# Four fused convolution and feed-forward layers: product G as two half sums in two steps, halves added by ScalarE and VectorE, products reordered, B loaded early

### What does this kernel compute?

```python
# _layer: weight = SCALE * w * s[sample, input channel], divided by its norm (demod)
#   same: conv, 3 taps | upsample: transposed conv, stride 2, then blur | downsample: blur, then conv, stride 2
TYPES = ('same', 'upsample', 'same', 'downsample')
for i, typ in enumerate(TYPES):
    out = _layer(out, style, weights[i], biases[i], mod_w[i], mod_b[i], typ)

x = x + _L0_ffn_ref(_L0_cond_ref(x, cond_512, ...), ...)   # fp8-quantised 1024x1024 product
x = x + _L1_ffn_ref(_L1_cond_ref(x, cond_512, ...), ...)   # product + top-2 of 16 experts, rank 64
x = x + _L2_ffn_ref(_L2_cond_ref(x, cond_512, ...), ...)   # product + sparsemax over 8 experts, rank 16
x = x + _L3_ffn_ref(_L3_cond_ref(x, cond_512, ...), ...)   # low-rank gated unit, 2752 wide
```

### What was edited?

G is no longer five shifts of K = 128 with 256 columns each. The combined rows of the upsampling weights are cut so that two matmuls, at shifts 0 and 2, make two half sums that lie on opposite halves of the partitions, 64 columns apart, in banks 5 and 6. ScalarE copies each half across to the other partitions into `g_f`, VectorE adds the sums in PSUM to it, then ScalarE and VectorE split the result into its two parts. The scale `s_u` moves from G to U. A has 64 zero columns on each side in its high part.

On TensorE, G of the next pair now stands between the halves of the main product, transposes between the halves of conv0, and A (of the pair after next) behind conv0. G waits for the output addition of the pair before, since it uses the banks of the feed-forward product; the feed-forward product and the edge product wait for the sum. In the expert stage of layer 1 the first six of eight blocks of B are loaded in the convolution phase, all eight have buffers of their own, and the first product waits for each block by itself instead of for all.

```diff
-        As = sb2("a", [P, 2, 4 * C])
+        As = [sb("a_hi", [P, 2, 6 * C], F32R), sb("a_lo", [P, 2, 4 * C], F32R)]
+        g_f = sb("g_f", [P, 2, HALF])
...
             def edges_p():
                 pe.wait_ge(ue_ready, n)
+                pe.wait_ge(g_summed, g0 + 1)
...
             def weights_a(p):
                 pe.wait_ge(zl_ready, 2 * (g0 + p) + 2)
-                wait_pos(pe, gl_ready, 2 * (g0 + p) - 1)
+                wait_pos(pe, al_ready, 2 * (g0 + p))
...
             def weights_g(p):
+                pe.wait_ge(al_ready, 2 * (g0 + p) + 2)
+                if with_ffn and not (isinstance(p, int) and p < 2):
+                    pe.wait_ge(xo_ready, r0 + p - 1)
                 for h in range(2):
-                    if h == 0:
-                        pe.wait_ge(al_ready, 2 * (g0 + p) + 2)
-                    else:
-                        pe.wait_ge(ul_ready, 2 * (g0 + p) + 1)
-                    bank = 2 if h == 0 else 0
                     k = 0
-                    for e in range(-2, 3):
-                        at = (2 - e) * C
-                        for ws, ms in PASSES:
-                            mm = nc.tensor.matmul(ps[:, bank, at:at + 4 * C],
-                                                  c_part[ws][:, UT + at:UT + at + P], As[ms][:, h, :],
-                                                  start=(k == 0), stop=(k == 14), skip_group_check=True)
+                    for ws, ms in PASSES:
+                        for b in (0, 2):
+                            weights = c_part[ws][:, UT + (b + 1) * C:UT + (b + 3) * C]
+                            if k < 2:
+                                out, moving = ps[:, 5 + h, (b + b // 2) * C:(b + b // 2 + 5) * C], \
+                                    As[0][:, h, b // 2 * C:(b // 2 + 5) * C]
+                            else:
+                                out = ps[:, 5 + h, (b + 1) * C:(b + 5) * C]
+                                moving = As[1][:, h, :] if ms else As[0][:, h, C:5 * C]
+                            mm = nc.tensor.matmul(out, weights, moving, start=(k == 0), stop=(k == 5),
+                                                  skip_group_check=True)
                             k += 1
                     mm.then_inc(g_done, 1)
...
-            def ffn(p):
+            def ffn(p, ahead):
                 pe.wait_ge(hl_ready, g0 + p + 1)
+                if with_ffn and ahead:
+                    pe.wait_ge(g_summed, g0 + p + 2)
...
+                main_half(p, 0)
                 if ahead:
-                    weights_a(p + 1)
-                if layer == 3 and not first:
+                    weights_g(p + 1)
+                if layer == 3:
                     transpose_p(p - 1)
-                main(p)
+                main_half(p, 1)
                 if ahead:
-                    conv0(p + 1)
+                    conv0_half(p + 1, 0)
                 transpose_h(p)
                 if ahead:
-                    weights_g(p + 1)
+                    conv0_half(p + 1, 1)
+                if ahead > 1:
+                    weights_a(p + 2)
                 if layer > 0:
-                    ffn(p)
+                    ffn(p, ahead)
...
+            def cross_g(p):
+                act.wait_ge(g_done, 2 * (g0 + p) + 2)
+                wait_pos(act, gl_ready, g0 + p)
+                nc.scalar.activation(g_f[0:C, :, C:HALF], ps[C:P, 5:7, 0:TAPS7], ACT.Copy).then_inc(g_crossed, 1)
+                nc.scalar.activation(g_f[C:P, :, 0:TAPS7], ps[0:C, 5:7, C:HALF], ACT.Copy).then_inc(g_crossed, 1)
+
+            def split_g(p):
+                act.wait_ge(g_summed, g0 + p + 1)
+                nc.scalar.activation(Gs[0][:, :, :], g_f[:, :, :], ACT.Copy).then_inc(gh_ready, 1)
...
-                read_h(p)
+                read_h(p, 0)
+                if ahead:
+                    cross_g(p + 1)
+                if layer == 3:
+                    tail_p(p - 1)
+                read_h(p, 1)
                 if ahead:
-                    read_u(p + 1)
+                    if layer == 0:
+                        split_g(p + 1)
+                    read_u(p + 1, 0)
                 split_h(p)
                 if ahead:
-                    read_g(p + 1)
+                    read_u(p + 1, 1)
+                    if layer > 0:
+                        split_g(p + 1)
...
+            def sum_g(p):
+                dve.wait_ge(g_crossed, 2 * (g0 + p) + 2)
+                v.tensor_tensor(g_f[:, :, :], ps[:, 5:7, :], g_f[:, :, :], ALU.add).then_inc(g_summed, 1)
+
+            def split_g(p):
+                dve.wait_ge(gh_ready, g0 + p + 1)
+                v.tensor_tensor(Gs[1][:, :, :], g_f[:, :, :], Gs[0][:, :, :].bitcast(F32),
+                                ALU.subtract).then_inc(gl_ready, 1)
...
                 if ahead:
-                    read_u(p + 1)
+                    sum_g(p + 1)
+                    if layer == 0:
+                        split_g(p + 1)
+                if layer == 3:
+                    tail_p(p - 1)
+                if ahead:
+                    read_u(p + 1, 0)
                 split_h(p)
                 if ahead:
-                    read_g(p + 1)
+                    read_u(p + 1, 1)
+                    if layer > 0:
+                        split_g(p + 1)
...
-            for k in range(KB):
-                if k >= 2:
-                    sp.wait_ge(b_lo, k - 1)
-                sp.dma_start(stage[:, k % 2, :], b_dram[k]).then_inc(loaded[k % 2], 16)
+            for k in range(AHEAD, KB):
+                sp.dma_start(raw(k), b_dram[k]).then_inc(loaded[k - AHEAD], 16)
...
                 for k in range(KB):
+                    if isinstance(p, int) and p == 0:
+                        pe.wait_ge(b_lo, k + 1)
...
-            pe.wait_ge(b_lo, KB)
```

More of the change, by code:

```diff
@@ L59 @@
 CW = 19 * P
+TAPS7 = 7 * C
 XW, UW, PW = 10, 8, 6
@@ L150 @@
 SLOTS = 4
+AHEAD = 6
 def load_planes(sp, xin, x_loaded, x_src, p):
@@ L198, in program @@
                     keep_sb("res", [P, NP, R1], F32)
+                    keep_sb("b_raw", [P, AHEAD, L], F32)
                 if layer == 3:
@@ L536, in conv_phase @@
         else:
-            stage = sb("stage", [P, SLOTS, KB * SMALL[2] if layer == 2 else L])
+            stage = kept["b_raw"] if layer == 1 else sb("stage", [P, SLOTS, KB * SMALL[2] if layer == 2 else L])
         if with_ffn:
@@ L576, in sb2_early @@
                 return [sb_early(name + "_hi", shape, F32R), sb_early(name + "_lo", shape, F32R)]
-            xe_f = sb_early("xe_f", [P, NP, 3, XW])
+            with ExitStack() as first:
+                XEs = [first.enter_context(nc.sbuf_tensor(lay + n, [P, NP, 3, XW], F32R)) for n in ("xe_hi", "xe_lo")]
+                xe_f = first.enter_context(nc.sbuf_tensor(lay + "xe_f", [P, NP, 3, XW], F32))
+            PEs = sb2_early("pe", [P, 2, NP * 3 * (PW + 1)])
+            UEs = sb2_early("ue", [P, NP * 3, UW])
             ue_f = sb_early("ue_f", [P, NP, 3 * UW])
@@ L582, in conv_phase @@
             bias_n = sb_early("bias_n", [P, L]) if with_ffn else None
[L583 to L586, removed]
         hs = sb("hs", [P, 2, HALF])
@@ L589, in conv_phase @@
             hsp = sb2("h", [P, KB, P])
+            VEs = [t[:, :, :].rearrange("p k m -> p (k m)")[:, 0:B * 27] for t in hsp]
+        else:
+            VEs = [t[:, :] for t in sb2("ve", [P, B * 27])]
         if with_ffn:
@@ L636, in conv_phase @@
         g_done, gh_ready, gl_ready = sem("g_done"), sem("gh_ready"), sem("gl_ready")
+        g_crossed, g_summed = sem("g_crossed"), sem("g_summed")
         m_done, hs_ready, hs_patched = sem("m_done"), sem("hs_ready"), sem("hs_patched")
@@ L762, in _ @@
             over_pairs(sp, iteration)
+            if layer == 1:
+                for k in range(len(chunks) - SLOTS, len(chunks)):
+                    wait_lo(sp, k)
+                for k in range(AHEAD):
+                    sp.dma_start(kept["b_raw"][:, k, :],
+                                 d["ffn1_b"][k * P:(k + 1) * P, :]).then_inc(sem("e_b_ahead"), 16)
             if layer == 2:
@@ L827, in conv0, with conv0_half @@
                 for h in range(2):
[L828 to L831, removed]
-                        for ws, ms in PASSES:
[L833 to L836, removed]
+                    conv0_half(p, h)
+            def conv0_half(p, h):
+                pe.wait_ge(xl_ready, 2 * (g0 + p) + h + 1)
+                wait_pos(pe, ul_ready, 2 * (g0 + p))
+                k = 0
+                for t in range(2):
+                    for ws, ms in PASSES:
+                        mm = nc.tensor.matmul(ps[:, h, :], c_part[ws][:, B0 + t * P:B0 + (t + 1) * P],
+                                              Xs[ms][:, h, t:t + HALF], start=(k == 0), stop=(k == 5))
+                        k += 1
+                mm.then_inc(c0_done, 1)
             def weights_a(p):
                 pe.wait_ge(zl_ready, 2 * (g0 + p) + 2)
-                wait_pos(pe, gl_ready, 2 * (g0 + p) - 1)
```

(151 more changed lines are left out.)

### What did one profiled run look like?

One profiled execution on the slowest core, in us unless ns is written; L12 is line 12 of the kernel. 1 busy time (PEld: TensorE's weight loads), 2 busy tenths in 40 slices (PEclk: granted clock), 3 DMA queues, 4 the chain that ended last, 5 costly groups with the idle time before them and its releaser, 6 DMA issues. The chain is left out here.

```text
span 2373.7 us, 31991 instructions
## 1 busy us (share of the span) xinstructions
PE 2155.4 (91%) x10892; PEld 1795.2 (76%) x10900; DVE 1124.8 (47%) x1999; ACT 781.0 (33%) x1288; POOL 418.9 (18%) x465
## 2 busy tenths in 40 slices
PE   2689967699999995999799999998999999989998
PEld 2578852388888884888688888886898978867886
DVE  5656669864444434222544443435444434454443
ACT  2255541232333222000332222222445444432442
POOL 4012115410011000000211111111000013352334
PEclk9899978899999997999899999997999999999999
DMA  5333314521121113222421111113010111123113
GB/s 139 123 102 90 89 49 159 184 91 53 58 66 62 53 45 115 71 88 97 132 86 53 53 53 53 53 45 103 18 35 27 36 29 47 46 101 104 47 46 145
DMA packets 98096, 180.76 MB, mean 76 GB/s; under 512 B 21120, under 2 KB 50816, under 8 KB 97280
## 3 DMA queue, kind: packets, MB, share of 16 engines
q1 hardware_dynamic: 96768, 178.16, 23.8%
q10 hardware_dynamic: 1280, 1.97, 0.4%
HBM read 126.02 MB, written 45.68 MB: 72 GB/s over the span
## 5 line engine op out<-in xcount | busy, mean ns | idle before, releaser
L881 PE MATMUL ps<-l_u_hi,l_g_hi 128*128 128x512 f32 x512 | 206.6, 404 | 19.7 <-DVE hmax L1197 19.7
L881 PE MATMUL ps<-l_u_lo,l_g_hi 128*128 128x512 f32 x512 | 204.2, 399 | 0.0
L881 PE MATMUL ps<-l_u_hi,l_g_lo 128*128 128x512 f32 x512 | 203.9, 398 | 0.0
L1180 DVE TENSOR_TENSOR l_u_lo<-ps,l_u_hi 128x512 fp32r<-128x512 f32 x128 | 88.2, 692 | 218.7 <-ACT l_u_hi L1018 218.7
L864 PE MATMUL ps<-l_a_hi,c_hi 128*128 128x256 f32 x640 | 186.5, 291 | 0.0
L864 PE MATMUL ps<-l_a_hi,c_lo 128*128 128x256 f32 x640 | 181.4, 283 | 0.0
L864 PE MATMUL ps<-l_a_lo,c_hi 128*128 128x256 f32 x640 | 181.1, 283 | 0.0
L118 POOL TENSOR_TENSOR l_hs<-l_EY,ones 128x4 f32<-128x4 f32 x128 | 28.6, 224 | 824.3 <-ACT l_hs L1029 824.3
L932 PE MATMUL ps<-l_w_hi,l_h_hi 128*128 128x512 f32 x512 | 166.9, 407 | 0.0
L932 PE MATMUL ps<-l_w_lo,l_h_hi 128*128 128x512 f32 x512 | 162.5, 399 | 0.0
L932 PE MATMUL ps<-l_w_hi,l_h_lo 128*128 128x512 f32 x512 | 161.8, 397 | 0.0
(11 more groups left out here) (310 smaller groups left out, 5052.3 us busy)
## 6 DMA issues: line engine op xcount, KB each, us to landing
xin<-x SPq DMA_DIRECT2D x96, 256.0 KB, 3.9
l_xr<-x SPq DMA_DIRECT2D x32, 512.0 KB, 4.5
x<-l_xr SPq DMA_DIRECT2D x32, 512.0 KB, 2.6
l_stage<-in_ffn_w SPq DMA_DIRECT2D x24, 512.0 KB, 4.1
v<-in_ffn_v SPq DMA_DIRECT2D x84, 128.0 KB, 2.7
xnat<-in_x SPq DMA_DIRECT2D x16, 512.0 KB, 3.4
xin<-xpl SPq DMA_DIRECT2D x64, 128.0 KB, 2.9
q_xr<-in_x SPq DMA_DIRECT2D x16, 512.0 KB, 4.0
```

Of the source, the lines that this page charges most:

```text
L881: mm = nc.tensor.matmul(ps[:, 3 + h, :], Gs[ws][:, h, at:at + P], Us[ms][:, h, 1 + q:1 + q + HALF], start=(k == 0), stop=(k == 11))
L1180: v.tensor_tensor(Us[1][:, h, 1:HALF + 1], ps[:, h, :], Us[0][:, h, 1:HALF + 1].bitcast(F32), ALU.subtract).then_inc(ul_ready, 1)
```

### What were the times without the change?

| | before |
|---|---|
| time, median of 3 runs | 2365.88 us (2364.84 to 2366.65) |
| profiled execution: time / span | 2375.52 us / 2373.7 us |
| TensorE busy | 2155.4 us (91%), mean granted clock 0.957 |
| VectorE busy | 1124.8 us (47%) |
| ScalarE busy | 781.0 us (33%) |
| GpSimd busy | 418.9 us (18%) |
| DMA | 180.76 MB, mean 76 GB/s |

### Did it help?

Change in run time: -4.1%.

| | before | changed |
|---|---|---|
| time, median | 2366.27 us (2364.84 to 2371.56) | 2269.09 us (2266.53 to 2273.95) |
| ratio, 95% interval | | 0.9588 (0.9566 to 0.961) |
| profiled execution: time / span | 2375.52 / 2373.7 us | 2273.95 / 2272.1 us |
| TensorE busy / matmuls and transposes | 2155.4 us / 10892 | 2043.1 us / 9740 |
| VectorE, ScalarE busy | 1124.8, 781.0 us | 1192.0, 880.9 us |

What follows compares the result with a forecast made beforehand. The prediction took TensorE to bound the convolution phases. From 2365.9 us it took 130 (columns of G) and 14 (early B), and added 12 (feed-forward waits) and 5 (starts): 2239 us, predicted as 2240, range 2212 to 2285.

Steps and rivals of the forecast that it cites:

- The columns are worth about 130 us on TensorE: Product G in the convolutions: 7,680 columns a pair fall to 3,328, worth 139 us, taken as 130 us for last-matmul latency.
- ScalarE and VectorE have room, at 10 to 10.5 us a pair in layer 0: Layer 0: with the added copies and passes both engines need some 10 to 10.5 us a pair, below TensorE's 12 us.
- So the sums stay behind the main product and the input convolution: Convolution pairs: the sums of G run behind the second half of the main product and the input convolution.
- The feed-forward product waits 0.2 us a pair for the split of H, 12 us in all: Feed-forward product: 2.3 us of work behind the transposes, covered by 2.4 us; 0.2 us a pair charged, 12 us.
- The output addition ahead of G is just hidden: Ahead of G: the previous pair's output addition, 1.22 us, is just hidden by the first half of the main product.
- Starts cost 5 us in all: Starts, where the edge products wait for the first sum of G: 5 us charged for slower starts.
- Loading B early saves 14 us: B's load: loading early should remove most of an 18.2 us wait, taken as 14 us.
- The way to a slower kernel, a chain of copies and sums exposed in each pair: Every pair: copies, sum and splits (about 5.3 us) exposed, 3.3 us net over 64 pairs, about 2565 us; slower 0.03.

### Why the prediction held, with its centre 29 us too low

The main cause is the shorter G on TensorE, which bounds the convolutions, in a new order of the products that lets it count. G's line fell from 245.95 to 109.20 us. With as many columns put back into the changed kernel the time rose by 150 us, from 2269 to 2419 us, above the 2366 us of the kernel before; with the short G alone in the old order it fell by only 36 us. The forecast was 2240 us, range 2212 to 2285; measured were 2269 us.

- **The columns are worth about 130 us on TensorE.** About right: 136.8 us by the line of G, 2.14 us a pair.
- **ScalarE and VectorE have room, at 10 to 10.5 us a pair in layer 0.** About right as busy time: 95.78 and 96.13 us in the 120 us window of the changed kernel, 9.7 pairs at 62 matmuls, are 9.9 us a pair for each.
- **So the sums stay behind the main product and the input convolution.** Wrong in layer 0. There the queue, not the busy time, ends last: VectorE splits G, then U, then reduces H, and the next main product waits for that reduction, 0.39 us in ten pairs and 0.24 to 1.29 us in three more. The changed kernel's layer 0 (VectorE, then TensorE):

```profile
243.11 1.23 DVE L1243 TENSOR_TENSOR l_g_lo<-l_g_f,l_g_hi 128x1024 fp32r<-128x1024 f32 x1 [1.60 <-ACT l_g_hi L1061]
244.25 0.74 DVE L1233 SCALAR_TENSOR_TENSOR l_u_lo<-ps,s_u,l_u_hi 128x512 fp32r<-128x512 f32 x1
244.91 1.21 DVE L1254 TENSOR_REDUCE hmax<-l_hs 128x1024 f32 x1
...
246.27 0.47 PE L907 MATMUL ps<-l_u_hi,l_g_hi 128*128 128x512 f32 x1 [0.39 <-DVE hmax L1254]
```

- **The feed-forward product waits 0.2 us a pair for the split of H, 12 us in all.** The forecast charged it to all 64 pairs, though the 16 of layer 0 have no such product, and the wait did not come about. In the steady pairs of layers 1 to 3 TensorE waits for nothing, as in this window of layer 2 in the changed kernel:

```profile
1180.00:1240.00 60.00, 60.00 (x302) 50.13 (x301) 28.30 (x65) 24.09 (x36) 7.83 (x12) 1.00 0.22 70
```

Something else cost more than the 12 us: of the 2.14 us of each shorter G, the steady pairs of layers 1 to 3 kept 1.84, 1.89 and 1.73 us, those of layer 0 1.64, in all 23 us less. In a pair of layer 1 (before at 700 us, changed at 705 us) G fell from 3.64 to 1.52 us from its first matmul to the next product's, while the input convolution, now in two halves, rose from 2.79 to 2.88 us, A from 1.06 to 1.15 and the first feed-forward product from 1.71 to 1.81. The feed-forward product began at 716.93 us, 0.05 us behind the end of the split of H, so the cover was just long enough, and a wait of less than 0.1 us may stand in A's share. The rest seems to be lost at the seams between more and shorter products; that was read from the traces, not tested. The forecast charged 11 us too little here and credited the columns with 7 us too little, and it was luck that the two nearly cancel.

- **The output addition ahead of G is just hidden.** Right: in layer 1 it ran from 705.18 to 706.40 us, behind the first matmuls of the main product, and G began at 707.78 us without a wait.
- **Starts cost 5 us in all.** Wrong, and most of the error. Had all 64 pairs gained what the steady ones gained, the convolutions would be 16 x (1.64 + 1.84 + 1.89 + 1.73) = 114 us shorter, near the 118 us that the forecast had for them ahead of the starts (130 - 12). They are 81 us shorter in the two profiled executions (101.6 - 20.3). So some 32 us, and not 5, were lost in the first and last pairs and the stretches between. In layer 0 the edge product waits 4.68 us for the first sum, and what follows runs at a lower granted clock. The edge product's first matmul in the changed kernel, then windows from the end of G over the edge product to the end of the first main product, before and changed:

```profile
73.96 0.58 PE L807 MATMUL ps<-l_ue_hi,c_hi 64*128 64x288 f32 x1 [4.68 <-DVE l_g_f L1239]
...
67.00:81.00 14.00, 14.00 (x85) 12.57 (x85) 12.23 (x28) 4.13 (x8) 0.00 (x0) 1.00 0.35 122
...
67.00:88.00 21.00, 16.32 (x70) 14.11 (x69) 14.16 (x31) 5.93 (x10) 0.00 (x0) 0.76 0.24 82
```

The main product's 24 matmuls took 7.28 us there, 5.75 us before. Giving the first G of each layer banks of its own took that wait away, but the time did not change beyond the noise (2266.84 us, ratio to before 0.9588, as without it): TensorE then waits for the split of G in VectorE's queue, in three starts 13.7 us together. Which part of the 32 us belongs to which step of the starts stays open.

- **Loading B early saves 14 us.** A little small: with B loaded as before the kernel took 2286.06 us, 17 us more.
- **Where the products stand.** The forecast counted the cut as the gain and took the order as the way to hide the sums. The order turned out to be a condition: the short G in the old order and banks, with the sums left out and nothing else changed, took 2330.3 us and saved 36 us, since A then waited 1.80 us for G in nearly each pair of layer 0 and the feed-forward product for H in the other layers. The new order with the long G is 53 us slower than the kernel before; together, without the early B, short G and new order save 80 us.
- **The way to a slower kernel, a chain of copies and sums exposed in each pair,** did not come about: the main product's wait for the low part of G is 1.1 us over the whole span.

### What carries over to other kernels?

When a product on the bounding engine is made shorter, look first at what runs beside it: its length may also have covered another engine's work, as here, where the gain came only once other products had been moved there. Judge that by the queue order of the other engines, not by their share of busy time, and count the first pair of each stage by itself: here the starts and ends cost 32 us where 5 had been allowed. A wait taken away in a start is worth little if another one ends soon behind it.

### What did the runs show of the hardware?

- VectorE's subtractions with both inputs in SBUF and GpSimd's work hold each other up, and the one that starts later pays. In the changed kernel with the columns of G put back, the split of G (which reads SBUF, where the kernel before read PSUM) took 2.86 us instead of 1.23 when it began 0.14 us behind a GpSimd copy of 1.92 us. In the changed kernel it began ahead of that copy, kept its 1.22 us, and the copy took 2.88 us:

```profile
168.31 1.22 DVE L1243 TENSOR_TENSOR l_g_lo<-l_g_f,l_g_hi 128x1024 fp32r<-128x1024 f32 x1 [1.60 <-ACT l_g_hi L1061]
168.44 2.88 POOL L119 TENSOR_TENSOR xpl<-xnat,ones 128x1024 f32<-128x1024 f32 x1 [0.74 <-DMA xnat<-in_x]
```

  With the first G in banks of its own, the two-part split of the input in the start of layer 1 took 5.64 us instead of 1.41 beside 5.10 us of GpSimd. The Trainium skill, page "SBUF — State Buffer", section "Who interferes with whom", says that a VectorE instruction with two SBUF inputs contends with a GpSimd instruction that reads SBUF, that the ports which they share are an exclusive lock, and that the order of issue decides which of two blocks. The trace agrees: with the columns put back GpSimd's copy ends at 244.59 + 1.92 = 246.51 us and the split at 244.73 + 2.86 = 247.59 us, 1.08 us later, near its own 1.23 us.
- A pause of 4.68 us of TensorE cost more than itself: in layer 0's start of the changed kernel the granted clock was 0.76 in the 21 us around it, against 1.00 in the kernel before, which has no such pause, so part of the work ran at 1.2 GHz instead of 2.4. With the first G in banks of its own, and so with pauses of at most 1.08 us there, it was 1.00 in the same 21 us.
